# One Macaron layer on one core: all five instruction lists in another order

## The diff under test

The same instructions, with the same waits, stand in another order in all five lists. Nothing but the string `ORDER` differs.

```diff
@@ -26,37 +26,38 @@
 
 ORDER = {
     "PE": """
-    S.k0 S.k1 S.c0 S.w0 S.w1 A.gu0 S.w2 A.gu1 A.gu2 S.w3 S.e0 S.e1 S.p0 S.w4 S.c1 A.gu3 S.w5 S.p1 A.gu4 S.c2 S.w6
-    S.w7 S.p2 S.p3 A.gu5 S.p4 S.p5 A.gu6 S.c3 S.w8 A.gu7 S.w9 S.p6 S.c4 S.p7 C.gu0 S.p8 S.w10 S.c5 S.w11 C.gu1 S.w12
-    C.gu2 C.gu3 S.w13 S.w14 S.c6 S.p9 A.dn0 C.gu4 S.w15 S.w16 C.gu5 A.dn1 S.p10 S.w17 S.c7 A.dn2 S.p11 S.w18 S.p12
-    C.gu6 A.dn3 S.c8 S.w19 C.gu7 S.p13 S.w20 S.p14 S.p15 S.p16 S.c9 S.w21 C.dn0 S.w22 S.p17 S.w23 R.xt0 S.c10 S.p18
-    S.p19 S.w24 C.dn1 S.c11 S.p20 S.w25 S.w26 R.rb0 S.c12 S.p21 S.p22 S.p23 R.bt0 S.w27 S.w28 S.c13 C.dn2 S.p24
-    S.p25 R.z0 S.w29 S.c14 S.w30 S.p26 S.p27 S.w31 S.p28 S.c15 S.p29 C.dn3 S.p30 S.p31
+    S.c0 S.k0 S.k1 A.gu0 S.w0 S.w1 S.e0 S.e1 S.w2 A.gu1 A.gu2 S.c1 S.w3 S.w4 A.gu3 A.gu4 A.gu5 S.p0 S.w5 S.c2 S.w6
+    S.p1 S.p2 S.w7 S.p3 S.w8 A.gu6 S.p4 S.w9 S.c3 A.gu7 C.gu0 S.p5 S.w10 S.p6 S.p7 S.c4 C.gu1 S.w11 C.gu2 S.c5 S.w12
+    S.w13 A.dn0 C.gu3 C.gu4 S.p8 S.p9 S.c6 S.w14 S.w15 A.dn1 C.gu5 S.c7 S.p10 S.p11 S.w16 A.dn2 C.gu6 S.w17 S.p12
+    S.c8 C.gu7 A.dn3 S.w18 S.p13 S.p14 S.w19 S.w20 S.c9 S.p15 S.w21 S.p16 S.p17 S.p18 S.c10 C.dn0 S.w22 S.w23 S.p19
+    S.p20 R.xt0 S.c11 S.w24 S.w25 R.rb0 S.c12 S.w26 S.p21 S.w27 C.dn1 R.bt0 S.p22 S.p23 S.p24 S.p25 S.c13 S.w28
+    S.w29 R.z0 S.c14 C.dn2 S.w30 S.w31 S.p26 S.p27 S.c15 S.p28 C.dn3 S.p29 S.p30 S.p31
     """,
     "DVE": """
-    S.k0 S.k1 S.g0 S.g1 S.p0 A.hid0 S.g2 C.xa0 C.xa1 A.hid1 C.xs0 S.p1 A.am0 A.hid2 S.g3 S.g4 C.xm0 S.p2 S.p3 A.hid3
-    S.g5 A.am1 C.xm1 A.qs0 S.p4 A.hid4 S.g6 S.p5 S.g7 A.hid5 C.qy0 C.qy1 A.hid6 A.qm0 A.qm1 S.p6 S.p7 A.am2 S.g8
-    A.hid7 S.g9 A.am3 S.p8 A.qs1 S.p9 A.qv0 C.hid0 S.g10 S.g11 A.qm2 C.hid1 S.p10 C.am0 C.hid2 S.g12 S.p11 A.qv1
-    A.qm3 A.qv2 C.hid3 S.g13 C.am1 S.g14 C.hid4 A.res0 C.qs0 A.qv3 S.p12 S.g15 S.p13 A.res1 S.g16 C.qm0 S.g17 S.p14
-    A.res2 C.hid5 S.p15 C.qm1 C.qv0 S.g18 C.am2 A.res3 C.hid6 S.p16 S.g19 C.hid7 S.p17 C.qv1 C.am3 S.p18 C.qs1 S.g20
-    S.g21 S.p19 S.g22 S.g23 C.qm2 C.qm3 C.res0 S.p20 S.p21 S.g24 C.res1 S.p22 S.p23 C.qv2 S.g25 S.g26 N.xa0 N.xa1
-    S.p24 S.p25 N.xs0 R.tb0 R.cb0 R.sc0 S.g27 S.p26 S.g28 S.p27 C.qv3 N.xm0 N.xm1 S.g29 S.p28 S.p29 S.g30 C.res2
-    S.g31 N.qy0 N.qy1 S.p30 S.p31 C.res3 R.dt0 S.y0
+    S.k0 S.k1 S.g0 S.g1 S.p0 A.hid0 S.g2 S.p1 C.xa0 C.xa1 A.hid1 C.xs0 A.hid2 S.g3 C.xm0 S.p2 S.p3 A.hid3 A.am0
+    A.am1 A.hid4 S.g4 C.qy0 C.xm1 A.qs0 A.hid5 S.g5 S.g6 S.p4 S.g7 A.qm0 S.p5 S.g8 A.hid6 S.p6 S.p7 C.qy1 A.qm1
+    A.hid7 S.g9 A.am2 A.am3 C.hid0 A.qv0 A.qs1 S.p8 S.g10 C.hid1 S.p9 S.g11 A.qv1 C.am0 A.qm2 A.qm3 S.p10 C.hid2
+    S.p11 S.g12 C.hid3 S.g13 A.qv2 C.am1 A.res0 C.qs0 C.hid4 S.p12 S.p13 S.g14 S.g15 A.res1 C.qm0 A.qv3 S.p14 S.p15
+    C.hid5 A.res2 S.g16 C.qm1 C.qv0 C.hid6 S.p16 C.am2 C.hid7 S.g17 C.am3 A.res3 C.qs1 S.g18 S.p17 S.g19 S.g20 S.p18
+    S.p19 S.g21 C.qv1 C.qm2 C.qm3 S.p20 S.p21 C.res0 S.g22 S.g23 S.p22 S.p23 S.g24 S.g25 S.p24 S.g26 N.xa0 N.xa1
+    S.p25 C.qv2 C.qv3 N.xs0 R.tb0 S.g27 R.cb0 S.p26 R.sc0 S.p27 C.res1 N.xm0 S.g28 S.g29 S.p28 N.qy0 S.p29 N.xm1
+    C.res2 S.g30 S.g31 S.p30 S.p31 C.res3 R.dt0 N.qy1 S.y0
     """,
     "ACT": """
-    S.d0 S.d1 S.d2 C.sq0 A.gu0 C.ln0 A.gu1 A.gu2 S.d3 S.d4 S.d5 C.ax0 A.gu3 C.ax1 A.gu4 S.d6 S.d7 S.d8 A.gu5 A.sh0
-    A.ah0 A.gu6 A.ah1 A.gu7 S.d9 S.d10 S.d11 S.d12 S.d13 C.gu0 A.sh1 C.gu1 A.ah2 A.ah3 C.gu2 C.gu3 S.d14 C.gu4 S.d15
-    S.d16 S.d17 C.ah0 S.d18 C.ah1 C.sh0 C.gu5 S.d19 S.d20 S.d21 C.gu6 C.gu7 R.sq0 S.d22 S.d23 R.ln0 N.sm0 C.ah2
-    C.sh1 C.ah3 S.d24 N.sq0 R.xt0 S.d25 S.d26 N.ln0 R.rb0 R.ch0 S.d27 S.d28 S.d29 N.ax0 N.ax1 S.d30 S.d31 R.z0 R.xh0
+    S.d0 S.d1 S.d2 S.d3 C.sq0 A.gu0 C.ln0 A.gu1 A.gu2 S.d4 S.d5 C.ax0 A.gu3 C.ax1 A.gu4 A.gu5 S.d6 S.d7 S.d8 S.d9
+    A.ah0 S.d10 A.gu6 A.ah1 A.gu7 C.gu0 A.sh0 S.d11 S.d12 A.sh1 C.gu1 C.gu2 A.ah2 A.ah3 S.d13 C.gu3 C.gu4 S.d14
+    S.d15 S.d16 C.gu5 C.sh0 C.ah0 C.ah1 S.d17 C.gu6 C.gu7 S.d18 S.d19 S.d20 S.d21 R.sq0 S.d22 S.d23 N.sm0 C.ah2
+    C.ah3 C.sh1 R.ln0 N.sq0 R.xt0 S.d24 S.d25 S.d26 S.d27 S.d28 N.ln0 R.rb0 R.ch0 S.d29 R.xh0 S.d30 N.ax0 N.ax1
+    S.d31 R.z0
     """,
     "POOL": """
-    C.mn0 C.ln0 C.xv0 C.xv1 C.mx0 C.mx1 A.mv0 A.mv1 A.sl0 A.mh0 A.mh1 A.qp0 A.sl1 A.mv2 A.mv3 A.qp1 A.mh2 A.mh3
-    A.qp2 C.mv0 C.mv1 A.qp3 C.mh0 C.mh1 R.mn0 C.sl0 C.qp0 R.ln0 C.qp1 C.mv2 C.mv3 C.sl1 N.mn0 C.mh2 N.ln0 C.qp2
-    C.mh3 R.nb0 N.xv0 C.qp3 N.xv1 N.mx0 N.mx1 R.xl0
+    C.mn0 C.ln0 C.xv0 C.xv1 C.mx0 C.mx1 A.mv0 A.mv1 A.mh0 A.mh1 A.sl0 A.sl1 A.qp0 A.mv2 A.mv3 A.qp1 A.mh2 A.mh3
+    A.qp2 A.qp3 C.mv0 C.mv1 C.mh0 C.sl0 C.mh1 C.qp0 R.mn0 C.mv2 R.ln0 C.mv3 C.qp1 N.mn0 C.mh2 C.sl1 N.ln0 C.qp2
+    C.mh3 C.qp3 R.nb0 N.xv0 N.xv1 N.mx0 N.mx1 R.xl0
     """,
     "SP": """
-    S.bl5 S.keep0 S.bl6 S.bl4 C.tx0 S.bl7 A.ht0 S.bl8 C.tx1 S.bl9 A.ht1 S.bl10 A.ht2 S.bl11 A.ht3 N.load0 C.ht0
-    S.bl12 C.ht1 S.bl13 S.bl15 S.bl14 C.ht2 R.sb0 C.ht3 R.pb1 R.pb0 R.pb2 N.tx0 R.sb1 R.pb3 N.tx1 C.store0
+    S.keep0 S.bl4 C.tx0 S.bl5 S.bl8 S.bl7 S.bl6 C.tx1 A.ht0 A.ht1 S.bl10 A.ht2 A.ht3 S.bl9 S.bl12 S.bl11 N.load0
+    C.ht0 S.bl13 S.bl15 C.ht1 S.bl14 C.ht2 C.ht3 R.sb0 N.tx0 R.pb0 R.pb1 R.pb2 R.pb3 R.sb1 N.tx1 C.store0
     """,
 }
 
```

## The program it belongs to

```python
def fp4_quant_dequant(x):            # blocks of 16 along the last dimension
    scale = jnp.maximum(jnp.max(jnp.abs(xb), axis=-1, keepdims=True) / 6.0, 1e-12)
    idx = jnp.searchsorted(_MID, jnp.abs(xb / scale))
    return _GRID[idx] * jnp.sign(xb / scale) * scale
def ffn(x):                          # 256 -> 704 -> 256, both operands quantized
    h = silu(fp4_linear(x, w_gate)) * fp4_linear(x, w_up)
    return fp4_linear(h, w_down)
def ssm(x):                          # 16 states for each of 256 features
    dt = softplus((x @ W_dt1 + b_dt1) @ W_dt2 + b_dt2)
    tmp = A * dt[..., None]
    h = scan over 512 positions of (exp(tmp), expm1(tmp) / tmp * dt * B * x)
    return sum(h * C, axis=-1) + D * x
x = x + 0.5 * ffn(layernorm(x))
x = x + ssm(layernorm(x))
x = x + 0.5 * ffn(layernorm(x))
```

## The kernel as it stood

| what | value |
|---|---|
| time, median of 3 runs | 3653.5 us (3651.2 to 3664.1) |
| profiled execution | 3657.69 us, span 3655.6 us |
| VectorE busy | 3410.7 us (93%) |
| TensorE busy | 3150.6 us (86%), mean granted clock 0.957 |
| ScalarE busy | 2554.1 us (70%) |
| GpSimd busy | 2357.1 us (64%) |

### One profiled run, no edit

The page is one execution under the profiler, slowest core; times in us unless marked ns, Lnnn a source line. Parts: engine busy times, 40 slices in busy tenths (PEclk is TensorE's granted clock), DMA queues, the critical chain, the costliest instruction groups (busy, mean ns, idle before and its releaser), DMA issues. The chain is left out here.

```text
span 3655.6 us, 77448 instructions
## 1 busy us (share of the span) xinstructions
PE 3150.6 (86%) x28460; PEld 2436.3 (67%) x28460; DVE 3410.7 (93%) x5385; ACT 2554.1 (70%) x4388; POOL 2357.1 (64%) x2008
## 2 busy tenths in 40 slices
PE   0479989999989989898898999899899989989985
PEld 0256677777667677766776777677777767767763
DVE  4589999999999999999999999999999999999995
ACT  1267777777777777777777777777777777777761
POOL 2346666776666677666667766666776666677644
PEclk9889999999999999999999999999999999999997
DMA  4143444445444444544444344445434444444441
GB/s 132 26 82 73 97 90 104 88 89 105 84 95 94 98 91 92 105 84 99 90 104 95 83 104 86 98 90 104 90 88 106 84 93 96 99 90 92 95 87 41
DMA packets 892017, 333.10 MB, mean 91 GB/s; under 512 B 782712, under 2 KB 817657, under 8 KB 891641
## 3 DMA queue, kind: packets, MB, share of 16 engines
q1 hardware_dynamic: 891640, 328.15, 44.0%
HBM read 157.57 MB, written 27.53 MB: 51 GB/s over the span
## 5 line engine op out<-in xcount | busy, mean ns | idle before, releaser
L822 DVE TENSOR_TENSOR_SCAN state<-w_ps,decay 128x512 f32<-128x512 f32 x1024 | 1229.8, 1214 | 45.9 <-PE w_ps L1331 37.5
L1256 PE MATMUL gu_ps<-wgu,qxT 128*128 128x352 f16 x6144 | 1040.5, 320 | 46.2 <-DMA qxT<-qx 22.1
L1331 PE MATMUL w_ps<-bdif,x_parts 128*128 128x129 f16 (+1 forms) x12288 | 909.2, 227 | 94.4 <-DVE c_state L813 47.1
L1331 PEld LDWEIGHTS w_ps<-bdif,x_parts 128*128 128x128 f16 x12288 | 821.9, 100 | 200.6 <-issue 153.0
L1256 PEld LDWEIGHTS gu_ps<-wgu,qxT 128*128 128x128 f16 x6144 | 596.2, 100 | 374.3 <-DVE hid L737 54.7
L832 DVE SCALAR_TENSOR_TENSOR c_state<-state,inv_A,rep_ps 128x512 f32<-128x512 f32 x1024 | 729.5, 732 | 0.7 <-PE y_ps L1351 0.7
L1144 ACT ACTIVATE decay<-dt,A_sb 128x512 f32<-128x512 f32 x1024 | 671.9, 711 | 77.3 <-DVE dt L808 48.3
L1351 PE MATMUL y_ps<-ident,c_state 128*128 128x128 f32 x4352 | 602.7, 274 | 76.3 <-DVE c_state L832 76.2
L1090 ACT ACTIVATE gate<-gu_ps,w_back 128x352 f32<-128x352 f32 x512 | 283.4, 554 | 523.9 <-PE gu_ps L1256 522.0
L571 POOL TENSOR_TENSOR val<-val,magic 128x704 f32<-128x704 f32 x256 | 430.1, 1680 | 235.3 <-DVE magic L765 235.3
L1351 PEld LDWEIGHTS y_ps<-ident,c_state 128*128 128x128 f32 x4352 | 488.9, 141 | 134.4 <-DVE c_state L832 103.4
(11 more groups left out here) (158 smaller groups left out, 3742.7 us busy)
## 6 DMA issues: line engine op xcount, KB each, us to landing
bdif<-b_img SPq DMA_DIRECT2D x512, 264.0 KB, 3.1
x_in<-in_L_attn_x SPq DMA_DIRECT2D x32, 512.0 KB, 3.9
x_s<-x_a SPq DMA_DIRECT2D x32, 512.0 KB, 3.7
out<-x_out SPq DMA_DIRECT2D x32, 512.0 KB, 6.1
b_img<-blank SPq DMA_DIRECT2D x2, 4224.0 KB, 18.9
qhT<-qh SPq DMA_TRANSPOSE x256, 3.5
qxT<-qx SPq DMA_TRANSPOSE x128, 3.5
b_img<-B_pm SPq DMA_DIRECT2D x64, 32.0 KB, 7.7
```

The costliest lines, as they stand in the source:

```text
L822: v.tensor_tensor_scan(state[:, n % 2, gi, :], w_ps[:, gi, :], decay[:, n % 2, gi, :], 0.0, ALU.add, ALU.mult).then_inc(state_ready.sem, 1)
L1256: last = te.matmul(gu_ps[:, m, 0:FH], qxT[:, t // 2, 4 * (t % 2) + xp * G + c], wgu[:, c, wp, a:a + FH], start=begin, stop=end)
L1331: last = te.matmul(w_ps[:, gi, t * P:t * P + wide], x_parts[:, seq % 2, xp, t, gi * P:(gi + 1) * P], bdif[:, n % NB, t, 0:wide, bp], start ...
```

## A guess before measuring

The prediction took VectorE to bound the kernel, busy 1169.29 of 1200 us in the middle stretch. It summed 3653.5 - 75 (waits removed) + 30 (first scan later) to 3608 us, between 3560 and 3660.

## Timing with the edit

The kernel now needs 2.5% less time.

The kernel after takes 3566.7 us (median; 3562.6 to 3570.1), beside 3655.5 us for the kernel before, four runs of each: the ratio is 0.9754 with a 95% interval of 0.9731 to 0.9777, 88.8 us less. Its profiled execution has a span of 3568.1 us, 87.5 us less than before.

The account below looks back on a forecast made before the run.

Parts of the forecast that it names:

- VectorE bounds the kernel, and its busy time holds a wait: Middle stretch: VectorE busy 1169.29 of 1200 us; only the 31 us idle and waits counted as busy can be won.
- The scales lose most of 66 us: VectorE's 128 small scale instructions: each waits 0.515 us on average for GpSimd's low part, 66 us, most of it to go.
- The high parts lose half of 34 us: VectorE's 256 high parts: mean 1024 ns against 0.89 us when clear, 34 us of wait, about half to go.
- A net 75 us of wait: VectorE's path: most of the scales' 66 us plus about half of the high parts' 34 us, some 75 us gained.
- About 30 us given back ahead of the first scan: Iteration start: TensorE runs A.gu0 ahead of S.w0, so the first scan may wait 1 us longer, about 30 us in 32 iterations.
- The way to a slower kernel, by late low parts: GpSimd's low parts 1.4 us later twice an iteration, VectorE waiting for down products: 90 us, giving 3698 us; slower: 0.12.

## Afterwards

### Why the prediction was right in direction and half the size

It forecast 3608 us between 3560 and 3660; the kernel took 3566.7 us, inside the range, and the gain was 89 us instead of 46. The main cause is the one it named: VectorE no longer sits inside its small scale instruction, and inside the high part behind it, until an instruction of GpSimd has ended. (The high part is VectorE's product of the rounded hidden values with the high half of the scales, the low part GpSimd's product with the low half.) When the two low parts that GpSimd ran at that moment were cut to 64 of 704 columns in the old order, with no list changed, the kernel took 3573.9 us, and VectorE's busy time fell by 82.5 us while its idle time stayed within 1 us. The same cut in the new order brought only some 6 us (3561.1 us), so it is not the smaller work of GpSimd that brought the gain.

**VectorE bounds the kernel, and its busy time holds a wait: right.** The span fell by 87.5 us: 74.7 us are busy time of VectorE and 12.8 us its idle time.

**The scales lose most of 66 us: right.** Their 128 instructions went from 99.2 to 37.2 us, 62.0 us less: 60 of them were long before, and 2 after.

**The high parts lose half of 34 us: too small.** They went from 262.1 to 226.6 us, 35.5 us less. Behind a scale that came 1 us late, a high part started just after GpSimd's next values, and waited for these, 1.80 us instead of 0.89 here (VectorE, then GpSimd, in the kernel before):

```profile
1616.10 1.80 DVE L760 TENSOR_TENSOR qh<-grid,scale_hi 128x704 f16<-128x704 f16 x1
...
1615.77 3.38 POOL L563 TENSOR_TENSOR val<-hid,recip 128x704 f32<-128x704 f32 x2 [0.16 <-DVE recip L753]
```

With the low parts cut in the old order they lost 27.5 us without any move of their own.

**A net 75 us of wait: met (74.7 us), by luck, since two misses cancel.** The sum had no term for new waits. The new order lets the two rounding constants wait for GpSimd, 17.6 and 14.5 us more than before (84.4 to 102.0 and 37.2 to 51.7 us). The high parts' extra 18 us and smaller falls elsewhere (among them the parts of x 7.1 us, the limit on dt 4.6 us) made up for it. These groups do not add up to 74.7 us exactly, as the profile shows many instructions of VectorE beginning up to 0.1 us before the one ahead has ended.

**About 30 us given back ahead of the first scan: wrong, and this is the step that failed.** It said that the gate product, now ahead of the first scan products on TensorE, delays the scan by 1 us in each iteration. The idle time ahead of the scans fell by 5.0 us instead (kernel before, then after), and all of VectorE's idle time fell by 12.8 us:

```profile
L822 DVE TENSOR_TENSOR_SCAN state<-w_ps,decay 128x512 f32<-128x512 f32 x1024 | 1229.8, 1214 | 45.9 <-PE w_ps L1331 37.5
L823 DVE TENSOR_TENSOR_SCAN state<-w_ps,decay 128x512 f32<-128x512 f32 x1024 | 1216.0, 1208 | 40.9 <-PE w_ps L1332 40.1
```

The difference between 30 us more and 12.8 us less, 42.8 us, is nearly all that the forecast lacked (41.3 us). The timeline of TensorE at the start of an iteration shows it, of the kernel before and then of the kernel after:

```profile
1687.87 2.75 PE L1331 MATMUL w_ps<-bdif,x_parts 128*128 128x129 f16 x24 [1.58 <-DVE c_state L813]
```

```profile
1649.67 1.96 PE L1257 MATMUL gu_ps<-wgu,qxT 128*128 128x352 f16 x12
...
1652.01 1.57 PE L1332 MATMUL w_ps<-bdif,x_parts 128*128 128x129 f16 x24 [0.37 <-DVE c_state L814]
```

And by stretch, of the same two (span, busy time of PE, PEld, DVE, ACT, POOL, granted clock, transfers):

```profile
1686.30:1687.80 1.50, 0.00 (x0) 0.00 (x0) 1.50 (x8) 1.50 (x4) 0.20 (x1) 0.77 0.74 41
1687.80:1690.40 2.60, 2.53 (x24) 2.56 (x25) 1.49 (x2) 2.58 (x9) 0.54 (x2) 0.50 1.03 134
```

```profile
1649.60:1651.70 2.10, 2.03 (x13) 1.09 (x12) 2.10 (x10) 2.10 (x4) 0.20 (x1) 1.00 0.96 24
1651.90:1653.40 1.50, 1.40 (x24) 1.43 (x25) 0.98 (x2) 1.50 (x7) 0.00 (x0) 1.00 1.61 45
```

The gate product runs in 1.96 us in which TensorE otherwise waits for VectorE, which in that time adds up the scan's output of the sequence before and then reads the bank that the scan products overwrite. And after it the 24 scan products run at a granted clock of 1.00 and take 1.57 us, where after 1.58 us of idle they ran at 0.50, the level of 1.2 GHz, and took 2.75 us. So the first scan waits 0.52 us instead of 1.11: 1.11 us in 31 of the 32 iterations of the kernel before, 0.52 us in 29 of the 32 after. The gate product is also ready sooner, and VectorE's idle time ahead of the hidden halves that read it fell from 44.1 to 22.5 us; it was 43.2 us with the gate product put back behind the scan products. With the scan products put back ahead of the gate product in the new lists alone, the kernel took 3623.7 us, some 56 us more. The same place tried in the old lists alone gave 3651.5 us, a ratio of 0.9976 to the kernel before, some 9 us less: there the gate product met the low level of the clock in 15 of 32 iterations (3.3 to 3.7 us instead of 1.95), and the first scan then waited 2.2 to 3.9 us. In the new order that happened in 2 of 32. What keeps the clock up in the new order is not shown.

**The way to a slower kernel, by late low parts: real, but not in this change.** It said that GpSimd, held until the scales are there, delivers its low parts late and VectorE waits for the down products, at 3698 us. With the two moves on GpSimd alone in the old lists the kernel took 3691.2 us, and VectorE's idle time ahead of C's down products rose from 14.6 to 64.9 us. In the new order, whose GpSimd list holds the same two moves, it is 22.0 us: something else in the new lists keeps it low.

Two things stay open. One is which of the other moves keep that idle time low: of the moves on the other engines only the one on TensorE was tested alone. The other is which moves bring the 12.8 us by which the two orders still differ when the low parts are cut. VectorE's busy time is then the same within 3 us, and its idle time is 18 us less in the new order, with 24.8 us less ahead of the hidden halves (45.9 to 21.1 us) and some of it given back elsewhere.

### What to carry to other kernels

An instruction whose mean is far above its median (775 against 272 ns here) may be waiting inside: look at its shortest and longest cases, and at which instruction of GpSimd ends just when the long one does (0.26 and 1.27 us here). Such a wait on the bounding engine cost its full length here (82.5 us of busy time gone, 88 us less time) and hid in the busy share, so an engine that is 93% busy can still give 2.5%. Taking it away by moving one engine's list alone can cost more than it brings (33 us lost here for 66 us of wait removed in the scales); here it paid once the other lists had moved as well.

### What the runs showed of the hardware

In these traces instructions of VectorE and GpSimd shut each other out until the one that was first had ended, both ways. The scale that began at 1613.61 in the kernel before ended at 1614.88, when GpSimd's low part had ended at 1614.82. In the kernel after GpSimd's addition of the constant takes 2.10 us beside a high part of VectorE and 1.53 us elsewhere:

```profile
1680.48 1.21 DVE L823 TENSOR_TENSOR_SCAN state<-w_ps,decay 128x512 f32<-128x512 f32 x1
...
1704.11 0.88 DVE L761 TENSOR_TENSOR qh<-grid,scale_hi 128x704 f16<-128x704 f16 x1
...
1675.55 1.53 POOL L572 TENSOR_TENSOR val<-val,magic 128x704 f32<-128x704 f32 x1 [0.48 <-DVE magic L766]
...
1680.15 1.52 POOL L572 TENSOR_TENSOR val<-val,magic 128x704 f32<-128x704 f32 x1 [1.47 <-DVE magic L766]
...
1704.27 2.10 POOL L572 TENSOR_TENSOR val<-val,magic 128x704 f32<-128x704 f32 x1 [0.28 <-DVE magic L766]
```

Not every instruction of VectorE is concerned: the scan, which reads one operand from PSUM, takes 1.21 us beside the same addition. Nor is the maximum, which reads one tensor; its 256 cases in the kernel after lie between 851 and 887 ns:

```profile
L743 DVE TENSOR_REDUCE amax<-hid x256: 851/871/887, 134.3 to 3539.4; 128x44 f32<-128x704 f32 x128
```

The Trainium skill, SBUF — State Buffer, section "Who interferes with whom", says that the two engines share one pair of ports to the SBUF as an exclusive lock, taken by whichever issues first for its whole instruction, and that VectorE needs it for two inputs from the SBUF or in a mode that uses both ports, but never for a reduction. The trace agrees: 1.27 us against 0.26 for the scales, and no long case of the maximum.

Where two recorded starts are this close, they do not tell who came first. In the kernel before, VectorE's scale is shown from 1649.83 and GpSimd's low part from 1649.84, and it was VectorE that waited:

```profile
1649.83 1.45 DVE L750 TENSOR_SCALAR scale<-amax,h_min 128x88 f32<-128x88 f32 x1
...
1649.84 1.37 POOL L594 TENSOR_TENSOR qh<-grid,scale_lo 128x704 f16<-128x704 f16 x1
```

The granted clock of TensorE fell to 0.50 around an idle time of 1.58 us in the kernel before and of 2.14 us in the run with the scan products first, and the same 24 products then took 2.75 us instead of 1.57. That the idle time made it fall is not shown. In another iteration of the kernel before it fell while TensorE was busy with four fp32 products (0.68 from 403 to 405 us, then 0.50), and the 24 products took 2.75 us after only 0.37 us of idle. The Trainium skill, TensorE: Matmul & The Clock Gate, section "What's actually happening", describes such a halving of the clock by recent activity; the trace agrees on the two levels, 0.50 and 1.00.
